# Middle part of an eight-image block: ring of 20 tiles, tap products shared by ScalarE, GpSimd and VectorE

**Trace summary.** The page is one execution under the profiler, slowest core; times in us unless marked ns, Lnnn a source line. Parts: engine busy times, 40 slices in busy tenths (PEclk is TensorE's granted clock), DMA queues, the critical chain, the costliest instruction groups (busy, mean ns, idle before and its releaser), DMA issues.

```text
span 5897.5 us, 66628 instructions
## 1 busy us (share of the span) xinstructions
PE 5045.3 (86%) x13332; PEld 2302.8 (39%) x13332; DVE 4951.8 (84%) x5585; ACT 4123.9 (70%) x6080; POOL 220.3 (4%) x267
## 2 busy tenths in 40 slices
PE   1889999999999999999778898889887777777775
PEld 0334444444444444444234554445553222222222
DVE  7998988989889898995588988889846888888887
ACT  4887777777777777775345555555537888888887
POOL 0000000000000000000000000000001111111111
PEclk6999999999999999999889999999999999999998
DMA  8999999999999999999522222222217999999999
GB/s 340 371 357 427 427 426 427 421 427 419 427 419 427 426 420 423 369 393 352 189 72 86 93 100 86 86 86 100 94 63 175 236 235 236 236 236 236 236 237 225
DMA packets 279308, 1627.00 MB, mean 276 GB/s; under 512 B 32817, under 2 KB 33201, under 8 KB 115377
## 3 DMA queue, kind: packets, MB, share of 16 engines
q1 hardware_dynamic: 187056, 1022.13, 43.9%
q0 software_dynamic: 36864, 268.45, 21.9%
q10 hardware_dynamic: 55296, 335.57, 13.6%
HBM read 954.94 MB, written 671.09 MB: 276 GB/s over the span
## 4 chain that ended last, share of the span: by engine, by line
PE 52%; DMA 21%; DVE 13%; issue 7%; ACT 3%; DVEq 0%; ACTq 0%; POOLq 0%; SPq 0%; POOL 0%
DMA out_x<-arena 18%; PE ps L682 12%; PE ps L670 10%; PE ps L665 9%; PE ps L789 6%; PE ps L778 4%; PE ps L757 4%; PE ps L748 4%; DMA arena<-in_x 3%; DVE arena L1069 2%; DVE arena L1055 2%; ACT arena L627 2%; DVE arena L1084 2%; PE ps L766 2%; DVE arena L1208 1%
## 5 line engine op out<-in xcount | busy, mean ns | idle before, releaser
L862 PE MATMUL ps<-arena,c2T 128*128 128x512 f32 x2048 | 1033.7, 656 | 381.4 <-ACT arena L620 370.7
L670 PE MATMUL ps<-arena,w_center 128*128 128x512 f32 x2048 | 965.4, 595 | 25.1 <-DVE arena L1084 25.1
L682 PE MATMUL ps<-arena,w_c1b 128*128 128x512 f32 x2048 | 962.4, 614 | 10.6 <-DVE small L1033 10.3
L665 PE MATMUL ps<-arena,w_right 128*128 128x512 f32 x1920 | 911.7, 597 | 42.3 <-DVE w_right L1004 23.4
L1208 DVE SCALAR_TENSOR_TENSOR arena<-arena,taps (+1 forms) x1280 | 859.9, 745 | 4.0 <-issue 0.2
L862 PEld LDWEIGHTS ps<-arena,c2T 128*128 128x128 f32 x2048 | 404.2, 206 | 1010.2 <-ACT arena L620 569.3
L414 ACT ACTIVATE arena<-ps,small 128x1024 f32<-128x1024 f32 x512 | 567.9, 1109 | 318.6 <-PE ps L670 318.3
L620 ACT ACTIVATE arena<-ps,small 128x512 f32<-128x512 f32 x1024 | 713.6, 778 | 106.6 <-DVE arena L1307 94.9
L1055 DVE SCALAR_TENSOR_TENSOR arena<-arena,shift 128x2048 f32<-128x2048 f32 x256 | 601.2, 2348 | 194.0 <-DMA arena<-in_x 138.1
L392 ACT ACTIVATE ps<-arena 128x1024 f32<-128x1024 f32 x512 | 526.3, 1028 | 170.2 <-ACT arena L414 160.3
L1069 DVE SCALAR_TENSOR_TENSOR arena<-arena,shift 128x2048 f32<-128x2048 f32 x256 | 598.1, 2336 | 1.4
(11 more groups left out here) (162 smaller groups left out, 4877.1 us busy)
## 6 DMA issues: line engine op xcount, KB each, us to landing
arena<-in_x SPq DMA_DIRECT2D x400, 1024.0 KB, 15.9
out_x<-arena ACTq DMA_DIRECT2D x256, 1024.0 KB, 9.0
arena<-out_x SPq DMA_DIRECT2D x256, 1024.0 KB, 16.8
out_x<-arena POOLq DMA_DIRECT2D x256, 1024.0 KB, 17.0
arena<-in_x SPq DMA_DIRECT2D x112, 1152.0 KB, 15.4
y_dram<-arena ACTq DMA_DIRECT2D x128, 512.0 KB, 8.5
arena<-y_dram SPq DMA_DIRECT2D x128, 512.0 KB, 3.6
h_dram<-arena SPq DMA_DIRECT2D x256, 256.0 KB, 2.0
```

Of the source, the lines that this page charges most:

```text
L665: mm(ps[:, r, :], w_right[:, :], u_buf[k][:, 2 * r:2 * r + 2, 2:W + 2], start=False, stop=False, skip_group_check=True)
L670: last = mm(ps[:, r, :], w_center[:, :], v_buf[k][:, r * BANK:(r + 1) * BANK], start=False, stop=True, skip_group_check=True)
L682: last = mm(ps[:, 4 + s % 2, :], w_c1b[:, q, :], cells[:, q // 2, q % 2, :, :], start=(q == 0), stop=(q == 3))
L862: last = mm(ps[:, 4 * k + q, :], c2T[:, q, :], h2_in[s // 2][:, k * HC:(k + 1) * HC], start=True, stop=True)
```

**Old kernel.**

- median of 3 runs: 5902.05 us (5900.05 to 5905.13)
- profiled execution: 5899.37 us, span 5897.5 us
- busy share of the span: PE 86%, DVE 84%, ACT 70%, POOL 4%
- middle part: 2882 (first h) to about 4440 us (last h2)
- 2882 to 3024, taps of image 0 alone: 142 us: PE busy 79.5, DVE 130.9, ACT 65.4; granted clock 0.78
- 3024 to 4330, taps and convolutions: 1306 us: PE busy 1149.9, DVE 1103.6, ACT 704.7; granted clock 0.93
- 4330 to 4440, convolutions of image 7 alone: 110 us
- GpSimd from 20 us to 4400 us: nothing

**Computes.**

```python
h = gelu(batchnorm(conv1x1(haar_dwt(x), w_c1, b_c1), bn1_g, bn1_b))
res = h
o = dwconv3x3(h, dw_w, dw_b)              # nine taps per channel
o = layernorm_chw(o, gn_g, gn_b)          # over all channels and pixels of an image
o = gelu(conv1x1(o, pw1_w, pw1_b))
o = conv1x1(o, pw2_w, pw2_b)
h = o + res                               # h2
h = gelu(batchnorm(conv1x1(h, w_c2, b_c2), bn2_g, bn2_b))
return haar_idwt(...)
```

**Modification.** The middle part is one run over all 128 tiles. h lives in a ring of 20 tiles, the taps' sum o in another of 20, and h2 overwrites o; the convolutions follow 19 steps behind the taps, across images, in operations of 1,024 pixels where halves of 512 were. y1 is loaded two tiles ahead. TensorE has no taps any more: ScalarE puts the centre tap in PSUM and forms a second product for GpSimd, GpSimd forms two and adds the three, VectorE adds five taps in PSUM and then GpSimd's sum. The Gram matrix is summed in PSUM over an image. The loops are written out, and some tensors share the arena.

```diff
-PE_TAPS = [(0, 0), (0, 1)]
-DVE_TAPS = [(0, 2), (1, 0), (1, 2), (2, 0), (2, 1), (2, 2)]
-ADDS = len(DVE_TAPS) - 1
-DW_LAG = 2
-TAP_LAG = 3
-SQ_LAG = 4
+POOL_TAPS = [(1, 0), (1, 2), (0, 0)]
+DVE_TAPS = [(0, 1), (0, 2), (2, 0), (2, 1), (2, 2)]
+EARLY = 3
+TILES = B * NT
+RING = 20
+OLD_LAG = RING - 1
...
+        h_rows = cut((RING * TROWS + 2) * (HW + 2)).rearrange("p (r c) -> p r c", c=HW + 2)
+        o_ring = [cut(TILE) for _ in range(RING)]
+        y1_in = [cut(TILE) for _ in range(2)]
+        a_buf = cut(TILE)
         hT_buf = [cut(4 * (P + 1)).rearrange("p (k c) -> p k c", k=4) for _ in range(2)]
-        o_squares = cut(BANK // 2).bitcast(BF16)
+        o_squares = cut(TILE // 2).bitcast(BF16)
+        pool_a, pool_b, pool_sum = (cut(TILE) for _ in range(3))
...
+        z_bank = ps[:, 0:2, :]
+        ps_gram = ps[:, 3, 0:P + 1]
...
+        def dw(t):
+
+            return ps[:, 4 + 2 * (t % 2):6 + 2 * (t % 2), :].rearrange("p a (r c) -> p (a r) c", c=HW)
...
+        def tap_order(s):
+
+            late = [(s - 2, i) for i in range(EARLY, len(DVE_TAPS) + 1)]
+            early = [(s - 1, i) for i in range(EARLY)]
+            return [(t, i) for pair in zip(late, early) for t, i in pair if 0 <= t < TILES]
...
+        def norm_step(s):
+
+            return (s - NT - 2) // NT if s >= NT + 2 and (s - 2) % NT == 0 and s < TILES + NT else None
+
+        POOL_OPS = 2 * len(POOL_TAPS) - 2
...
+            for t in range(2):
+                sp.dma_start(y1_in[t], y1_dram[t]).then_inc(y1_loaded[t], 16)
+            for s in range(TILES + OLD_LAG):
+                q, t = s - OLD_LAG, s + 2
+                if t < TILES:
+
+                    sp.wait_ge(h_ready, nth(s))
+                    sp.dma_start(y1_in[t % 2], y1_dram[t]).then_inc(y1_loaded[t % 2], 16)
+                if q >= 0:
+                    sp.wait_ge(h2_ready, nth(q))
+
+                    if q >= 4:
+                        sp.wait_ge(h2_stored[q % 4], 16 * (q // 4))
+                    sp.dma_start(h2_dram[q], o_ring[q % RING]).then_inc(h2_stored[q % 4], 16)
...
+            def pool_tap(out, t, tap):
+                dy, dx = tap
+                pool.tensor_scalar(rows(out)[:, top(t, dy):end(t, dy), :], h_tile(t, dy, dx), tap_weight(dy, dx), 0.0,
+                                   ALU.mult, ALU.add).then_inc(pool_step, 1)
+            for t in range(TILES):
+                n = t * POOL_OPS
+                pool.wait_ge(h_ready, nth(t))
+                if t:
+                    pool.wait_ge(pool_step, n)
+                pool_tap(pool_a, t, POOL_TAPS[0])
+                pool.wait_ge(product_made, t + 1)
+                if t:
+                    pool.wait_ge(dw_acc, o_made(t - 1))
+                pool.wait_ge(pool_step, n + 1)
+                pool.tensor_tensor(pool_sum, pool_a, pool_b, ALU.add).then_inc(pool_step, 1)
+                pool.wait_ge(pool_step, n + 2)
+                pool_tap(pool_a, t, POOL_TAPS[2])
+                pool.wait_ge(pool_step, n + 3)
+                first, last = top(t, POOL_TAPS[2][0]) * HW, end(t, POOL_TAPS[2][0]) * HW
+                pool.tensor_tensor(pool_sum[:, first:last], pool_sum[:, first:last], pool_a[:, first:last],
+                                   ALU.add).then_inc(pool_step, 1)
...
+            def make_h(t):
+                p = t % RING
+                if t >= RING:
+                    act.wait_ge(h2_ready, nth(t - RING))
+                act.wait_ge(y1_loaded[t % 2], 16 * (t // 2) + 16)
+                y1 = rows(y1_in[t % 2])
+                if p == 0 and t % NT:
+                    nc.scalar.activation(h_rows[:, RING * TROWS + 1, 1:HW + 1], y1[:, 0, :], ACT.Gelu,
+                                         bias=h_bias, scale=h_scale)
+                if p == RING - 1 and t % NT != NT - 1:
+                    nc.scalar.activation(h_rows[:, 0, 1:HW + 1], y1[:, TROWS - 1, :], ACT.Gelu,
+                                         bias=h_bias, scale=h_scale)
+                nc.scalar.activation(h_tile(t), y1, ACT.Gelu, bias=h_bias, scale=h_scale).then_inc(h_ready, 1)
+            def make_a(q):
+                act.wait_ge(pw1_done, nth(q))
+                if q % NT == 0:
+                    act.wait_ge(ln_ready, q // NT + 1)
+                if q:
+                    act.wait_ge(pw2_done, nth(q - 1))
+                nc.scalar.activation(a_buf, z_bank.rearrange("p a n -> p (a n)"), ACT.Gelu,
+                                     bias=bias_pw1).then_inc(a_ready, 1)
+            def copy_hT(q, half):
+                n = q * 2 + half
+                act.wait_ge(hT_done, nth(n))
+                if q:
+                    act.wait_ge(gram_done, nth(n - 2))
+                nc.scalar.activation(hT_buf[half][:, :, 0:P], ps[:, 2, :].rearrange("p (k c) -> p k c", k=4),
+                                     ACT.Copy).then_inc(hT_ready, 1)
+            def put_tap(t):
+                act.wait_ge(h_ready, nth(t))
+                if t >= 2:
+                    act.wait_ge(dw_acc, o_made(t - 2))
+                nc.scalar.activation(dw(t), h_tile(t, *ACT_TAP), ACT.Copy,
+                                     scale=tap_weight(*ACT_TAP)).then_inc(dw_put, 1)
+            def make_product(t):
+                if t:
+                    act.wait_ge(pool_step, (t - 1) * POOL_OPS + 2)
+                nc.scalar.activation(rows(pool_b), h_tile(t, *POOL_TAPS[1]), ACT.Copy,
+                                     scale=tap_weight(*POOL_TAPS[1])).then_inc(product_made, 1)
+            def square_o(t):
+                m = t % NT
+                act.wait_ge(dw_acc, o_made(t))
+                if m == 0 and t:
+                    act.wait_ge(mom_ready, 2 * B + t // NT)
+                if t:
+                    act.wait_ge(o_squared, nth(t - 1))
+                nc.scalar.activation(o_squares, o_ring[t % RING], ACT.Square,
+                                     accum_out=sums_o[:, 1, m:m + 1]).then_inc(o_squared, 1)
             def warm_gelu(n):
                 act.wait_ge(warmed, n)
                 nc.scalar.activation(warm[:, :], ones[:, 0:1], ACT.Gelu).then_inc(warmed, 1)
+            warm_gelu(0)
+            for s in range(TILES + OLD_LAG + 1):
+                q = s - OLD_LAG
+                if s < TILES:
+                    make_h(s)
+                if 0 <= q < TILES:
+                    make_a(q)
+                if q >= 1:
+                    copy_hT(q - 1, 0)
+                b = norm_step(s)
+                if b is not None:
                     square_root(b + (2 * B + 2))
+                    warm_gelu(b + 1)
+                if s < TILES:
+                    put_tap(s)
+                if q >= 1:
+                    copy_hT(q - 1, 1)
+                if s < TILES:
+                    make_product(s)
+                if 0 <= s - 2 < TILES:
+                    square_o(s - 2)
...
+            def first_conv(q):
+                if q % NT == 0:
+                    pe.wait_ge(w_ready, q // NT + 1)
+                if q:
+                    pe.wait_ge(h2_ready, nth(q - 1))
                 for half in range(2):
+                    last = mm(z_bank[:, half, :], w_pw1b[:, :], o_ring[q % RING][:, half * BANK:(half + 1) * BANK],
+                              start=True, stop=True)
+                last.then_inc(pw1_done, 1)
+            def second_conv(q):
+                pe.wait_ge(a_ready, nth(q))
                 for half in range(2):
+                    last = mm(z_bank[:, half, :], pw2T[:, :], a_buf[:, half * BANK:(half + 1) * BANK],
+                              start=True, stop=True)
+                last.then_inc(pw2_done, 1)
+            def turn_h2(q, half):
+                n = q * 2 + half
+                pe.wait_ge(h2_ready, nth(q))
+                if n:
+                    pe.wait_ge(hT_ready, nth(n - 1))
+                for c in range(4):
+                    at_ = half * BANK + c * P
+                    last = nc.tensor.transpose(ps[:, 2, c * P:(c + 1) * P],
+                                               o_ring[q % RING][:, at_:at_ + P], ident[:, :])
+                last.then_inc(hT_done, 1)
+            def gram_half(q, half):
+                b, m = q // NT, q % NT
+                pe.wait_ge(hT_ready, nth(q * 2 + half))
+                if m == 0 and half == 0 and b:
+                    pe.wait_ge(gram_added, b)
+                for c in range(4):
+                    last = mm(ps_gram, hT_buf[half][:, c, 0:P], hT_buf[half][:, c, :],
+                              start=(m == 0 and half == 0 and c == 0),
+                              stop=(m == NT - 1 and half == 1 and c == 3), skip_group_check=True)
                 last.then_inc(gram_done, 1)
+            def norm_product(n, weights, vec, counter, out, made):
+                pe.wait_ge(counter, n)
+                mm(out, weights[:, :], vec, start=False, stop=True, skip_group_check=True).then_inc(made, 1)
             pe.wait_ge(bn1_ready, 1)
+            for s in range(TILES + OLD_LAG + 2):
```

(207 more changed lines are left out.)

177 lines of the change are left out of this document (26 added, 151 removed).

**Predicted.** Taking TensorE and VectorE as both full in a tile's step, it summed 148 + 968 + 124 + 96 to 1,336 us against 1,558 for the middle, 222 less, gave 20 back, and expected 5700 us, range 5630 to 5840.

**After the run.** The edit saved 5.1% of the run time.

The kernel after takes 5601.02 us (median of 4 runs, 5600.28 to 5602.23) against 5901.47 before: ratio 0.949, 95% interval 0.9474 to 0.9507, 300 us less. The forecast was 5700, with 5630 as its lower end.

The account below looks back on a forecast made before the run.

Parts of the forecast that it names:

- That TensorE and VectorE are both full in a step: In a tile's step of 9.78 us before the change, TensorE and VectorE were both taken to be full.
- VectorE's share is the number of its operations, not the elements: VectorE per step: fourteen operations of 512 elements at 0.67 us become seven of 1,024 at 1.2 us, a step of 8.5 us.
- The full step of 8.8 us: Middle part, taps and convolutions together: 110 steps at 8.8 us, 968 us, with waits between ACT, POOL and PE.
- The 20 us given back for engines waiting on each other: Middle part: 20 us of the 222 us saving given back for engines that wait on each other.
- The two ends: Middle part's ends: 20 steps of taps alone at 7.4 us, 148 us; 18 of convolutions alone at 6.9 us, 124 us.
- The boundaries at 12 us: Eight image boundaries inside the running loop, about 12 us each for small operations and the square root, 96 us.
- The rival that GpSimd takes 4 ns per element: GpSimd's operations at 4.1 us, chain 13.5 us per tile, 130 steps, about 6200 us; strongest way to slower (slower 0.12).
- The rival that TensorE's clock falls to half and lengthens the convolutions: TensorE's clock at half speed in the gaps, convolutions' round trip about 9.5 us; second, smaller way to slower (slower 0.12).

**Why the prediction was right in direction and wrong in size.**

The forecast was 5700 us, 201 less than before, with a range from 5630 to 5840; measured were 5601, 300 less, below the range. The main cause of the gain is as forecast: VectorE and TensorE, both full in a tile's step, were both relieved, and the taps of the next image now run through the boundary between images. The step fell from 9.78 to 8.29 us and an image of 16 steps from 186.5 to 143.5 us: 24 us of that are the steps, 19 the boundary, which fell from 30 us to 10.9. What failed is the size of the step: it was put at 8.8 us.

- **That TensorE and VectorE are both full in a step: right.** In a step of 9.78 us TensorE was busy for 9.77 and VectorE for 9.68. With 1.72 us taken off TensorE in the old kernel the step fell by only 0.30 us, to 9.48, and the time by 42 us; VectorE was then busy for all of the step. With 3.5 us of repeated transposes put on TensorE in the new kernel the step rose to 9.59 us and the time by 132. So relieving one engine alone would have left the step at about 9.5 us.
- **VectorE's share is the number of its operations, not the elements: right.** Fourteen operations of 512 elements and seven of 1,024 are the same elements. Splitting them again took the step from 8.29 to 9.12 us and the time up by 93. Of the 1.49 us of the step, then, 0.30 is TensorE's relief, 0.83 the larger operations, and the remaining 0.36 was not tried by a run; the Gram addition, which held VectorE for 0.20 us a tile before (3458.59 to 3458.79) and comes once an image now, would account for over half of it.
- **The full step of 8.8 us: the term that failed.** It was measured at 8.29. VectorE's seven operations at 1.2 us were put at 8.5 (7 x 1.2 = 8.4), and 0.3 more was added for waits between ScalarE, GpSimd and TensorE. There were no such waits: VectorE was busy for 104.47 of 104.47 us in an undisturbed stretch, and with GpSimd's third tap left out, half of its chain, the step stayed at 8.29. Of the 0.51 us too much, 0.3 were these waits and 0.2 the operations, which followed each other at 8.29/7 = 1.18 us. Over 110 steps that is 56 us, over half of the 99 missed. A chain that is shorter than the busiest engine's step isn't added to that step; here GpSimd's took about 7.5 us beside VectorE's 8.29 and cost nothing.
- **The 20 us given back for engines waiting on each other: wrong for the same reason,** the same worry counted twice. VectorE idled 22 us in the 985 of taps and convolutions together, and most of that, 12.5 us, was spent at the image boundaries, on ScalarE's sum of squares of an image's last tile; the forecast had a term of its own for the boundaries.
- **The two ends: too dear.** Taps alone with one boundary were put at 160 us and took 146.4; the convolutions alone with one at 136 and took 116.5. The steps of the convolutions alone took 6.55 us each, not 6.9. Together 33 us.
- **The boundaries at 12 us: right** (10.9: 143.5 less 16 x 8.29), but not for the reason given. Of the 10.9 us some 4 are small VectorE operations that stood until a GpSimd operation ended; with part of GpSimd's work left out they fell from 5.9 to 1.9 us a boundary, 32 us over the run. Holding the next image's taps, in the boundary's own step, behind the chain of mean and root cost only 6 us in all: VectorE waited 28 us more, but GpSimd stood still too (13.54 us at one boundary), and the small operations ran free. With the 3.5 us of transposes on TensorE and a step of 9.59 us, an image still took 22.6 us less than in the old kernel, 19.6 of them outside the steps. What made the boundary cheap, then, is that taps are at hand on both sides of it: VectorE's waits of three steps per image for the Gram matrix and the second convolution, 160 us in the old kernel, are down to 3.5. That last part is read from the traces; the ring was not undone by itself, so it is not shown by a run of its own.
- **The rival that GpSimd takes 4 ns per element, and so sets the pace with a time of about 6200 us: fell.** Its addition of 1,024 took 2.36 us and its product 1.12; a tile's chain of 1.24 + 2.37 + 1.13 + 2.38 us and some gaps is 7.5 us, under 8.29. It does set the pace where VectorE has six operations only: 7.49 us a tile with taps alone, 7.24 with half of GpSimd's work left out. The Trainium skill, GPSIMD Engine Reference, section 3.1, gives 4497 ns for an addition of 2,048 float32 elements and puts a two-input operation at about 2.6 cycles an element. Half of the 4497 ns, an estimate from that page, is 2.25 us for 1,024 elements; the 2.36 us measured here agree within 5%.
- **The rival that TensorE's clock falls to half and lengthens the convolutions: fell for the steps.** The granted clock was 0.96 over the stretch of taps and convolutions and 1.00 between two boundaries, though TensorE was busy only 84.31 of 104.47 us. It did fall at the boundaries: behind a pause of 7.9 us the granted clock was 0.56 (3325.4 to 3329.4), close to the lower of its two levels, and four first-convolution matmuls took 3.47 us instead of 1.98. That is inside the 10.9 us.

56, 20 and 33 us less, and 11.6 us more outside the middle part, make the 99 that were missed, to within 2 us. (The stretch has 111 full steps and not 110, 8 us more, and its six boundaries cost 1.1 us less each, 7 us; the two cancel.) The 11.6 us lost outside the middle part, 8.4 of them before it, stay unexplained: between 400 and 2800 us TensorE is busy for 98% of the time in both kernels, and the three large groups of matmuls ahead of the middle part take 2844.3 us together where they took 2839.5. No run was spent on it.

**What to carry to other kernels.**

When one engine is full and every other chain is shorter, forecast its own operations at the pace from start to start and add nothing for the others: here 8.29 us a step were VectorE's alone, and the 0.3 us added for the others were the error. Count an engine's operations, not only its elements: halving the count of 512-element operations was worth 0.83 us of 9.1 here. If GpSimd gets arithmetic beside VectorE, let VectorE's operations read one operand from SBUF only, the other from PSUM or, in operations of one column, as a per-partition scalar, and look at the smallest ones first: each can stand as long as a whole GpSimd operation. Change all of that form: with some rewritten, the wait passed to the next.

**What the runs showed of the hardware.**

- VectorE operations of one column with two inputs in SBUF, 0.16 us alone, took up to 2.2 us beside GpSimd, and ended when the running GpSimd operation did (at 3321.27 both; at 3323.71 and 3323.70; at 3454.20 both). The same values with one input as per-partition scalar took 0.21 us under a running GpSimd operation. The 640 taps with one input in PSUM did not suffer: 1.27 us on the mean with GpSimd's work whole and with half of it left out. The Trainium skill, SBUF — State Buffer, section "Who interferes with whom", has this rule: a VectorE instruction with two SBUF inputs contends with a GpSimd instruction that reads SBUF, and one with at most one SBUF input does not, outside the two-port modes. The trace agrees.
- A tensor_scalar with one SBUF input was held up as well where it was wider: the weights (128x128) took 1.16 us beside GpSimd and 0.28 in the old kernel, where GpSimd did nothing, and the operation of two columns 0.68 against 0.17; that of one column ran free (0.15 and 0.21 us under a running GpSimd operation). The same section of the Trainium skill counts tensor_scalar among the operations that can enter a two-port mode; the trace agrees with it, down to two columns.
- Removing some of the blocked operations moved the block to the next of that form: two of 1.79 and 0.81 us went to 0.21, and of those left one rose from 0.21 to 1.89 us, one from 0.22 to 0.90 and one from 0.22 to 0.46.
